# A graph layer and an eight-expert layer on one core: computing a row's two chosen experts from lists of rows

## The chip, the core and the metric

The kernel runs on one core of one Trainium2 chip. The metric is device time in microseconds (us) of one execution. The kernel before was timed three times: median 3614.79 us, lowest 3614.36, highest 3615.37.

The core has engines that run side by side, each with its own list of instructions in a fixed order: TensorE (PE, matmuls; its weight loads are listed as PEld), VectorE (DVE), ScalarE (ACT), GpSimd (POOL) and SyncE (SP, which here only waits, signals and starts transfers). They wait for each other through semaphores. Main memory is HBM; tiles are worked on in SBUF, and matmul results stand in eight PSUM banks.

## The reference

There are 12,500 nodes with 256 values each and 200,000 edges (src, dst), sorted by dst. dst is drawn as 12500 u² with u uniform, so the low rows have by far the most edges.

```python
h = layernorm(x)
agg = segment_sum(h[src], dst)                      # sum of the source rows of each node
z = (1 + eps) * h + agg
z = relu(z @ W1 + b1) @ W2 + b2                     # 256 x 256 each
x = x + relu(layernorm(z + h) * gamma + beta)

xn = layernorm(layernorm(x)) * gamma + beta
logits = xn @ Wr + br                               # 8 experts
top, idx = top_k(logits, 2);  w = softmax(top)      # two of them per row
y = sum over e of w[e] * (gelu(xn @ W1[e] + b1[e]) @ W2[e] + b2[e])   # 256 -> 512 -> 256, w[e] = 0 but for the two
out = x + y
```

## The kernel before

The rows are padded to 12,800, 100 windows of 128 rows. A first stage normalises x and writes it to HBM as `normed_rows`, each row as a pair of f16 halves (high and rest, 512 values, 1 KB). An index stage works out, for each window, the first tile of 128 edges that touches it (`lo_row`) and its number of batches (`nb_row`); a batch is U = 6 tiles.

Then come 25 steps of four windows. A step takes windows a, a+25, a+50 and a+75, with a from 24 down to 0, so each step has one window of the dense quarter; the last step has the densest window of all.

**Edges.** POOL (lines 519 to 538) goes over all batches in order: it waits until one of the G = 4 places of `ring` is free (L527), copies the batch's source numbers (L530) and issues six gathers, each of 128 rows of `normed_rows` into the ring (L534). SP passes on to PE that a batch has landed (L543 to 548). DVE makes a 0/1 matrix per tile, one column per row of the window (L1008). PE sums a batch by six matmuls of 512 columns into the window's PSUM bank (`sum_batches`, L564).

**The chain of a step.** `add_z` (DVE L1040, L1044) forms z from h and the sum; PE transposes it (`turn_z` L601), ACT copies, `gnn1` (L616), ACT relu, `gnn2` (L627), DVE adds the residual. Three layer norms follow (DVE moments, small steps for the reciprocal root, ACT `apply` L860), the transpose of the normalised rows (`turn_x` L639), the router (`route` L650), on DVE the two largest logits, on ACT the gate's tanh (L867), on DVE the eight gate weights `wf` of each row, zero for six of them.

**The experts.** Every expert is computed for all 512 rows of the step. f16 products are made exact by splitting both sides into a high and a rest half, three products each. `expert_in` (L684) makes 128 x 512 results for one quarter of the hidden layer of one expert; `gelu` on ACT is done twice per result, once in f32 (`g32`) and once rounded (`hid_hi`) (L878); DVE takes the difference (`rest_of_gelu` L1191); `expert_out` (L697) makes the 128 x 256 result of one window, with the bias by a product of gates and `b2s` before; DVE multiplies it with the window's gate and adds it to `y` (`add_y` L1199).

**Order.** Nothing is scheduled by a program: `body` writes each engine's order out by hand in 32 slots, one for each expert and hidden quarter, with the second product 5 slots behind (`LAG`). The parts of the chain for the next step and the edge sums are put between the slots (PARTS says after which slots how many batches are summed). The 16 pieces of the expert weights are loaded, scaled and split in the opening step (ACT L906 to 916, DVE L1227 to 1242). The finished `y` is stored by ACT (L889).

Of the kernel before, what the change touches and what calls it, by code (L numbers as in the profile page):

```python
# [9 lines left out]
P = 128  # L23
D, KD = 256, 2
H, KH, E = 512, 4, 8
WPS = 4
# [5 lines left out]
TC = 13  # L32
TPAD = TC * P

NOWHERE = ROWS
U = 6
DIV_BITS = 12
DIV_MUL = (1 << DIV_BITS) // U + 1
assert all(n * DIV_MUL >> DIV_BITS == n // U for n in range(TILES + U + 1))
G = 4  # L40
TCOLS = TILES + U + 1
# [5 lines left out]
ZN = 8  # L47
LAG = 5
NE = E * KH

PARTS = ((12, 2), (14, 1), (16, 1), (18, 1), (20, 1), (22, 1), (25, 1), (28, None))
RSQRT_SEED = float(0x5F3759DF)

# [30 lines left out]
def gnn_moe_kernel(nc, x, src_cols, dst_cols, dst_rows, gW1, gb1, gW2, gb2, geps, ggamma, gbeta,  # L84
                   fgamma, fbeta, fWr, fbr, fW1, fb1, fW2, fb2, out):
    table = nc.dram_tensor("normed_rows", (ROWS, 2 * D), F16, kind="Internal").ap()
    with ExitStack() as ctx:
# [8 lines left out]
        src_idx = sb("src_idx", [P, TCOLS], I32)  # L96
# [3 lines left out]
        lo_row = sb("lo_row", [1, 128], I32)  # L100
        nb_row = sb("nb_row", [1, 128], I32)
        rounds = sb("rounds", [1, 8], I32)
# [3 lines left out]
        iota8 = sb("iota8", [P, 8])  # L106
        zeros16 = sb("zeros16", [P, 512], F16)
# [4 lines left out]
        fgs, fbs = sb("fgs", [P, KD]), sb("fbs", [P, KD])  # L112
        fWrs, fbrs = sb("fWrs", [P, KD, E]), sb("fbrs", [P, E])
        fb1s = sb("fb1s", [P, E * KH])
        fb2s = sb("fb2s", [E, D])
        small = sb("small", [P, 5, 2 * CH])
        iota_k = sb("iota_k", [P, 2, P])

# [3 lines left out]


        with ExitStack() as first:
# [9 lines left out]
            rows_i = fsb("rows_i", [P, TC, P], I32)  # L134
            tmin, tmax = fsb("tmin", [P, TC]), fsb("tmax", [P, TC])
            base_end = fsb("base_end", [P, WINDOWS])
            tnum_i = fsb("tnum_i", [P, TC], I32)
            tnum = fsb("tnum", [P, 2, TC])
            base_i = fsb("base_i", [P, WINDOWS], I32)
            iota_i = fsb("iota_i", [P, P], I32)  # L140
            m1 = fsb("m1", [P, TC, WINDOWS])
            m2 = fsb("m2", [P, TC, WINDOWS])
# [3 lines left out]
            row_f = fsb("row_f", [1, 2, WINDOWS])  # L146
            total = fsb("total", [1, 1])
# [10 lines left out]
            ident_ready = first.enter_context(nc.semaphore("ident_ready"))  # L158
            act_chain = first.enter_context(nc.semaphore("act_chain0"))
# [5 lines left out]
            def _(sp):  # L165
                for u in range(XB):
                    sp.dma_start(xin[u][:], x_chunk[u]).then_inc(x_in[u], 16)
                for dst, source in ((rows_i[:], dst_rows.rearrange("(c p) e -> p c e", p=P)), (dst_i[:], dst_cols),
                                    (src_idx[:], src_cols)):
                    sp.dma_start(dst, source).then_inc(edges_in, 16)  # L170
                for c in range(CHUNKS):
# [6 lines left out]
                    sp.dma_start(table_chunk[c], pair[c % 2][:]).then_inc(pair_out[c % 2], 16)  # L178

# [8 lines left out]
            def _(pool):  # L188
                pool.memset(ident[:], 0.0).then_inc(pool_chain, 1)
                pool.wait_ge(pool_chain, 1)  # L190
                pool.sem_inc(pool_chain, -1)
                pool.affine_select(out=ident[:], in_=ident[:], compare_op=ALU.not_equal, fill=1.0, base=0,
                                   pattern=[[-1, P]], channel_multiplier=1).then_inc(ident_ready, 1)
                pool.iota(tnum_i[:], pattern=[[P, TC]], base=0, channel_multiplier=1)
                pool.iota(base_i[:], pattern=[[-P, STEPS], [STEPS * P, WPS]], base=(STEPS - 1) * P,
                          channel_multiplier=0)
                pool.iota(iota_i[:], pattern=[[1, P]], base=0, channel_multiplier=0)
                pool.memset(zeros16[:], 0.0)
                pool.memset(lo_row[:], 0)
                pool.memset(nb_row[:], 1 << 20).then_inc(pool_const, 1)  # L200
# [15 lines left out]
            def _(act):  # L216
                with nc.allow_non_contiguous_dma(reason="small constants, once"):
# [5 lines left out]
                        (fgs[:], fgamma.rearrange("(k p) -> p k", p=P)), (fbs[:], fbeta.rearrange("(k p) -> p k", p=P)),  # L223
                        (fWrs[:], fWr.rearrange("(k p) e -> p k e", p=P)), (fbrs[:], fbr.partition_broadcast(P)),
                        (fb1s[:], fb1.rearrange("e (j p) -> p (e j)", p=P)), (fb2s[:], fb2),
# [36 lines left out]
            def _(dve):  # L262
                def moments(c0, u):
# [43 lines left out]
                def over_k(a):  # L307
                    return a.unsqueeze(2).broadcast_to([P, TC, WINDOWS])

                def over_t(a):  # L310
                    return a.unsqueeze(1).broadcast_to([P, TC, WINDOWS])
# [1074 lines left out]
```

## Time and profile before

| | |
|---|---|
| median of three runs | 3614.79 us |
| span of the profiled execution | 4460.6 us (the page gives no time of its own beside the span) |
| PE, PEld busy | 74%, 44% of the span |
| DVE, ACT, POOL busy | 45%, 33%, 47% |
| DMA, mean over the span | 72 GB/s |
| read from HBM, written | 289.68 MB, 26.21 MB |

The profiled execution is longer than the timed ones, so durations below belong to the span and not to the median. A busy engine in these views is one with an instruction running; waiting for a semaphore and issuing a DMA from ACT or SP is not counted. Indirect DMAs issued by POOL are counted as POOL's work for the time that POOL makes their descriptors. "Granted clock" is the share of full speed that TensorE's throttle allowed. Names such as `L697` are lines of the kernel before.

### The profile page before, as it was taken

The page shows a single profiled execution, that of the slowest core. Times are in us where ns is not written, and L with a number is a line of the kernel's source. Part 1 is how long each engine was busy: PE and PEld are TensorE (multiplying, and loading weights), DVE is VectorE, ACT ScalarE, POOL GpSimd, SP SyncE. Part 2 cuts the span into 40 slices and gives each one's busy share as a digit, 9 for nine tenths or more (in the row PEclk, how much of TensorE's full clock was granted, in tenths as well). Part 3 has the DMA queues.
Part 4 walks back from the last instruction along what each step waited for, and adds up shares of the span by engine and source line. Part 5 has one row for each costly group of instructions (what it writes and reads, how often), then busy time and mean ns, then how long its engine had stood idle before and what let it go on. Part 6 is the DMA issues. An engine that isn't in the chain of part 4 may idle for free. (4 is left out here: it accounts for less than half of the span.)

```text
span 4460.6 us, 71888 instructions
## 1 busy us (share of the span) xinstructions
PE 3289.1 (74%) x18723; PEld 1977.7 (44%) x18724; DVE 2022.5 (45%) x5139; ACT 1472.6 (33%) x2454; POOL 2079.4 (47%) x2263
## 2 busy tenths in 40 slices
PE   0258878877877867888787878778777787674479
PEld 0024445444544544444454544445444444342256
DVE  7534445444534534544443454444443453442144
ACT  5323234333423423333332332333332332221144
POOL 3662533344354343444534535445445655757710
PEclk9869889889989989988898898888888998886699
DMA  7531221122122122122212212212222322323310
GB/s 224 178 94 32 76 62 46 51 63 66 51 76 70 50 67 60 58 60 69 70 54 74 76 47 80 69 54 80 72 59 75 89 66 78 90 69 89 92 29 10
DMA packets 159733, 320.85 MB, mean 72 GB/s; under 512 B 37728, under 2 KB 95592, under 8 KB 159336
## 3 DMA queue, kind: packets, MB, share of 16 engines
q0 software_dynamic: 92160, 251.78, 19.7%
q10 hardware_dynamic: 39288, 35.57, 2.7%
q1 hardware_dynamic: 27888, 28.68, 2.0%
q8 instruction: 192, 3.15, 0.3%
q14 instruction: 205, 1.68, 0.1%
HBM read 289.68 MB, written 26.21 MB: 71 GB/s over the span
## 5 line engine op out<-in xcount | busy, mean ns | idle before, releaser
L534 POOL DMA_INDIRECT ring<-normed_rows,idx_now x1920 | 1949.8, 1016 | 740.5 <-issue 530.7
L878 ACT ACTIVATE g<-psum,fb1s 128x512 f32<-128x512 f32 x800 | 549.2, 686 | 2444.0 <-ACTq L873 1192.4
L697 PE MATMUL psum<-w2hi,hid_hi 128*128 128x256 f16 x3200 | 918.0, 287 | 220.7 <-PEq L692 130.2
L1199 DVE SCALAR_TENSOR_TENSOR y<-psum,wf,y 128x256 f32<-128x256 f32 x800 | 385.3, 482 | 1316.5 <-DVEq L1196 1158.6
L697 PE MATMUL psum<-w2lo,hid_hi 128*128 128x256 f16 x3200 | 919.4, 287 | 66.8 <-issue 66.2
L697 PE MATMUL psum<-w2hi,hid_lo 128*128 128x256 f16 x3200 | 919.5, 287 | 58.0 <-issue 56.3
L684 PE MATMUL psum<-xThi,w1hi 128*128 128x512 f16 x1600 | 651.5, 407 | 234.7 <-PEq L680 82.7
L1191 DVE TENSOR_TENSOR hid_lo<-g,hid_hi 128x512 f16<-128x512 f32 x800 | 549.1, 686 | 441.1 <-DVEq L1190 307.1
L530 POOL COPY idx_now<-src_idx 128x6 int32 x320 | 76.9, 240 | 1366.8 <-POOLq L528 1365.0
L564 PE MATMUL psum<-ring,onehot 128*128 x1902 | 516.9, 413 | 251.1 <-PEq L560 154.0
L684 PE MATMUL psum<-xThi,w1lo 128*128 128x512 f16 x1600 | 651.6, 407 | 12.0 <-issue 11.5
L684 PE MATMUL psum<-xTlo,w1hi 128*128 128x512 f16 x1600 | 648.4, 405 | 7.5 <-issue 7.4
L878 ACT ACTIVATE hid_hi<-psum,fb1s 128x512 f16<-128x512 f32 x800 | 543.3, 679 | 0.0
L697 PEld LDWEIGHTS psum<-w2hi,hid_hi 128*128 128x128 f16 x3200 | 327.3, 102 | 394.4 <-issue 292.7
L697 PEld LDWEIGHTS psum<-w2lo,hid_hi 128*128 128x128 f16 x3200 | 327.1, 102 | 198.1 <-issue 95.0
L564 PEld LDWEIGHTS psum<-ring,onehot 128*128 x1902 | 188.0, 102 | 506.8 <-issue 351.6
L1008 DVE TENSOR_TENSOR onehot<-iota_k,dst_f 128x768 f32 x317 | 293.8, 958 | 221.0 <-DVEq L1005 145.6
L697 PEld LDWEIGHTS psum<-w2hi,hid_lo 128*128 128x128 f16 x3200 | 328.6, 103 | 130.6 <-issue 78.8
L684 PEld LDWEIGHTS psum<-xThi,w1hi 128*128 128x128 f16 x1600 | 166.3, 104 | 415.1 <-issue 311.4
L684 PEld LDWEIGHTS psum<-xTlo,w1hi 128*128 128x128 f16 x1600 | 165.2, 103 | 233.8 <-issue 70.0
L684 PEld LDWEIGHTS psum<-xThi,w1lo 128*128 128x128 f16 x1600 | 163.2, 102 | 145.9 <-issue 47.0
L601 PE MATMUL psum<-ident,z 128*128 128x128 f32 x200 | 46.6, 356 | 117.3 <-PEq L598 93.8
(125 smaller groups left out, 2263.4 us busy)
## 6 DMA issues: line engine op xcount, KB each, us to landing
ring<-normed_rows,idx_now POOLq DMA_INDIRECT x1920
xin<-in_x SPq DMA_DIRECT2D x10, 1280.0 KB, 9.4
normed_rows<-pair SPq DMA_DIRECT2D x10, 1280.0 KB
xw<-in_x ACTq DMA_DIRECT2D x25, 512.0 KB
out<-y ACTq DMA_DIRECT2D x25, 512.0 KB
g<-in_ffn_W ACTq DMA_DIRECT2D x16, 512.0 KB
rows_i<-in_dst_rows SPq DMA_DIRECT2D x1, 832.0 KB, 14.2
dst_i<-in_dst_cols SPq DMA_DIRECT2D x1, 785.0 KB, 11.9
```

Of the source, the lines that this page charges most:

```text
L530: pool.tensor_copy(idx_now[:, g, :], src_idx[:, bass.ds(at, U)]).then_inc(pool_step, 1)
L534: pool.indirect_dma_start(ring[:, (g * U + j) * 2 * D:(g * U + j + 1) * 2 * D], None, table, bass.IndirectOffsetOnAxis(ap=idx_now[:, g, j: ...
L564: ins = pe.matmul(agg(bank), onehot[:, bass.ds(at + j * P, P)], ring[:, bass.ds(row + j * 2 * D, 2 * D)], start=False, stop=False)
L601: ins = pe.transpose(bank[:, k * D + i * P:k * D + (i + 1) * P], z[:, 2 * p + i, k * P:(k + 1) * P], ident[:])
L684: ins = pe.matmul(f1(c), w[:, e, k, c * P:(c + 1) * P], v[s][:, k, :], start=(n == 0), stop=(n == 3 * KD - 1))
L697: ins = pe.matmul(f2(tb), v[e % 2][:, k, cols], w[:, e, k, :], start=(n == 0), stop=(n == 3 * KH - 1))
L878: ins = act.activation(dst, f1(c), ACT.Gelu, bias=fb1s[:, e * KH + c:e * KH + c + 1], scale=1.0 / WSCALE)
L1008: dve.tensor_tensor(onehot[:, bass.ds(to, U * P)].rearrange("p (t e) -> p t e", t=U), iota_k[:, half, :].unsqueeze(1).broadcast_to([P, U, P]),
L1191: dve.tensor_tensor(hid_lo[e % 2][:, c, :], g32[:, c, :], hid_hi[e % 2][:, c, :], ALU.subtract).then_inc(lo_ready, 1)
L1199: ins = dve.scalar_tensor_tensor(out=y[s][:, tb, :], in0=f2(tb), scalar=wf[s][:, tb, e:e + 1], in1=y[s][:, tb, :], op0=ALU.mult, op1=ALU.add)
```

## The change

Only the two chosen experts of each row are computed. For this the rows are sorted into a list for each expert, in HBM.

- **Lists.** `routed_rows` (`xs`) holds for each expert a stretch of CAP rows; a row is 272 values: the normalised row, its eight gates and its node number. For each step PE counts by 0/1 products how many rows before a row chose the same expert (`rank_rows`), DVE turns that into places (`places`), and POOL scatters the four windows twice, once for each choice: eight indirect DMAs of 128 rows (`send`).
- **Tiles.** Where an expert's list has 128 new rows, they make a tile. DVE writes up to NT = 8 tiles per step into a table (`pick_tiles`); ACT loads them back (`load_tile`), PE transposes them, ACT and DVE split them, PE multiplies with the weights of the expert whose number is read from the table into a register (`expert_in`, `expert_out`), the gelu is done once, ACT scales by the gate (`scale_out`), and POOL adds the 128 finished rows to `out` by an indirect DMA that accumulates in memory (`add_tile`). `out` was stored before with the graph layer's result. POOL waits for each addition before it goes on (`tile_added`). After the last step the lists are padded and 23 more tiles follow (TAIL).
- **Order.** Tiles start in step FFN_FROM = 3; the weights are prepared in steps 1 and 2. POOL works in sections, one per step: first the gathers of that step (`gather_rounds`, in rounds of eight batches), then eight times add, send, wait.
- **Edges.** A batch has U = 3 tiles, the ring holds G = 8. Windows are walked in order, from the highest rows to the lowest, four neighbours a step. If a window's first batch is the one that the window before ended with, it is not fetched again but summed from the ring (`held`). The source numbers of a batch are loaded by SP (`fetch`).

The diff, cut to what the steps below speak of:

```diff
-U = 6
-G = 4
+U = 3
+G = 8
+BEHIND = 2
+RW = 272
+NT = 8
+TAIL = 23
+FFN_FROM = 3
...
-            with pool.Fori(0, n_rounds):
-                for g in range(G):
-                    with pool.If(pool.snap(left) <= 0):
...
-                    pool.wait_ge(batch_used, 1)
...
-                    for j in range(U):
-                        pool.indirect_dma_start(
...
+            def gather_rounds(b):
...
+                    with pool.Fori(0, n):
+                        for g in range(G):
+                            pool.wait_ge(idx_in[g], 16)
+                            pool.sem_inc(idx_in[g], -16)
+                            for j in range(U):
+                                pool.indirect_dma_start(
...
+            def send(n):
+                i, j = n // 2, n % 2
+                pool.indirect_dma_start(xs, bass.IndirectOffsetOnAxis(ap=pos[:, j, i:i + 1], axis=0),
+                                        rows[:, i, :], None).then_inc(sent, 16)
+            def add_tile(q):
+                pool.wait_ge(ys_ready, 1)
+                pool.sem_inc(ys_ready, -1)
+                pool.indirect_dma_start(out, bass.IndirectOffsetOnAxis(ap=node[:, q:q + 1], axis=0),
+                                        ys[:, q, :], None, compute_op=ALU.add).then_inc(added, 16)
+            def tile_added(tiles_so_far):
+                pool.wait_ge(added, tiles_so_far * 16)
+                pool.sem_inc(ys_free, 1)
+            def rows_and_tiles(b):
+                for n in range(2 * WPS):
+                    add_tile(n)
+                    if n == 0:
+                        pool.wait_ge(pos_ready, 1)
+                        pool.sem_inc(pos_ready, -1)
+                    send(n)
+                    tile_added((b - FFN_FROM - 1) * NT + (n + 1))
...
+            with pool.Fori(FFN_FROM + 1, STEPS + 1) as b:
+                gather_rounds(b)
+                rows_and_tiles(b)
+            for m in range(NT + TAIL):
+                add_tile(m % NT)
+                tile_added((STEPS - FFN_FROM) * NT + m + 1)
...
-                        ins = pe.matmul(f1(c), w[:, e, k, c * P:(c + 1) * P], v[s][:, k, :],
+            def expert_in(m):
+                pe.reg_load(expert, tab[0:1, 1, m:m + 1])
+                at = pe.snap(pe.snap(expert, min_val=0, max_val=E - 1) * (KD * H))
...
+                for c in range(KH):
...
+                        for w, v in ((w1hi, xhi), (w1lo, xhi), (w1hi, xlo)):
+                            ins = pe.matmul(f1(m)[:, c * P:(c + 1) * P], w[:, bass.ds(at + (k * H + c * P), P)],
+                                            v[:, k * P:(k + 1) * P], start=(n == 0), stop=(n == 3 * KD - 1))
...
+            def load_tile(m):
+                act.reg_load(at_row, tab[0:1, 0, m:m + 1])
...
+                act.dma_start(tile_in[:, m % NT, :], xs[bass.ds(at, P), :]).then_inc(tile_dma[m % NT], 16)
...
-                for dst in (g32[:, c, :], hid_hi[e % 2][:, c, :]):
-                    ins = act.activation(dst, f1(c), ACT.Gelu, bias=fb1s[:, e * KH + c:e * KH + c + 1],
+                for c in range(KH):
+                    ins = act.activation(g32[m % 2][:, c * P:(c + 1) * P], f1(m)[:, c * P:(c + 1) * P], ACT.Gelu,
...
+                act.activation(hid_hi[m % 2][:], g32[m % 2][:], ACT.Identity).then_inc(g_ready, 1)
...
+            def scale_out(m):
...
+                act.wait_ge(ys_free, 1)
...
+                act.activation(ys[:, m % NT, :], f2, ACT.Copy, scale=tile_flat[:, bass.ds(gate, 1)])
+                act.activation(node[:, m % NT:m % NT + 1], tile_in.bitcast(I32)[:, m % NT, AT_ID:AT_ID + 1],
+                               ACT.Copy).then_inc(act_chain, 1)
...
+                if n == 31 and not (isinstance(b, int) and b + 1 < FFN_FROM):
+                    pick_tiles(NT, True)
```

POOL, in the loop over the batches of the kernel before; `ISA` rows are waits and register steps, and these rows stand four times in a round, once for each place of the ring:

```order
L522 ISA
L524 TENSOR_LOAD lo_row
L525 REGISTER_ALU
L525 TENSOR_LOAD nb_row
L521 UNCONDITIONAL_BRANCH
L529 ISA
L530 COPY idx_now<-src_idx 128x6
L534 DMA ring<-normed_rows,idx_now 128x512 x6
L537 ISA
L521 COMPARE_AND_BRANCH
```

POOL, in one section of the changed kernel (lines of the changed kernel; `out<-ys,node` is the addition, `routed_rows<-rows,pos` the scatter of rows to the lists):

```order
L600 TENSOR_LOAD rounds
L602 COMPARE_AND_BRANCH
L603 UNCONDITIONAL_BRANCH
L608 DMA ring<-normed_rows,idx_now 128x512 x24
L603 REGISTER_ALU
L603 COMPARE_AND_BRANCH
L602 UNCONDITIONAL_BRANCH
L620 DMA out<-ys,node 12800x256
L614 DMA routed_rows<-rows,pos 106368x272
L624 ISA
L620 DMA out<-ys,node 12800x256
L614 DMA routed_rows<-rows,pos 106368x272
```

Before, POOL's queue held gathers alone, and the wait for a free place of the ring stood before each batch. Now the gathers of a step stand in rounds of 24, the copy of the numbers is gone, and behind them stand eight additions and eight scatters, each pair with a wait (`L624 ISA`), before the next section's gathers.

PE, at the start of a step of the kernel before: the first slot of expert work, the router, and the begin of the second slot:

```order
L684 MATMUL psum<-xThi,w1hi 128x512
L684 MATMUL psum<-xThi,w1lo 128x512
L684 MATMUL psum<-xTlo,w1hi 128x512
L684 MATMUL psum<-xThi,w1hi 128x512
L684 MATMUL psum<-xThi,w1lo 128x512
L684 MATMUL psum<-xTlo,w1hi 128x512
L650 MATMUL psum<-fWrs,xT 128x8 x8
L684 MATMUL psum<-xThi,w1hi 128x512
```

PE, in a step of the changed kernel, from slot 2 on: the transpose of a tile, that of z, the counting products, and the first of the 24 products of a tile's first layer:

```order
L817 MATMUL psum<-ident,tile_in 128x128 x2
L745 MATMUL psum<-ident,z 128x128 x4
L805 MATMUL psum<-both,lower 128x32
L807 MATMUL psum<-both,ones 128x24
L807 MATMUL psum<-both,ones 128x16
L807 MATMUL psum<-both,ones 128x8
L809 MATMUL psum<-both,ones 128x8 x4
L821 TENSOR_LOAD tab
L829 ISA
L829 MATMUL psum<-xhi,w1hi 128x128
L829 REGISTER_ALU
L829 MATMUL psum<-xhi,w1lo 128x128
```

The products of an expert's first layer go from 512 columns to 128, and each group of three has two register steps before or in it, since the place of the weights is read from the table. The tile's work stands in the same queue as z's transposes and the edge sums, so each waits for what stands before it.

## Rows read from the trace of the kernel before

**Rows 1.** The page: span, and busy us, share and instructions of each engine.

```profile
span 4460.6 us, 71888 instructions
PE 3289.1 (74%) x18723; PEld 1977.7 (44%) x18724; DVE 2022.5 (45%) x5139; ACT 1472.6 (33%) x2454; POOL 2079.4 (47%) x2263
```

**Rows 2.** Stretches: length, busy us (count) of each engine, clock, DMA share, GB/s.

```profile
150.00:317.00 167.00, 65.45 (x211) 32.19 (x212) 62.98 (x137) 37.23 (x53) 118.14 (x127) 0.72 0.51 145
317.00:463.00 146.00, 118.26 (x685) 70.38 (x684) 71.02 (x191) 55.21 (x94) 52.50 (x59) 0.92 0.17 49
3912.00:4225.00 313.00, 186.02 (x902) 98.85 (x900) 95.34 (x214) 55.33 (x94) 200.58 (x227) 0.74 0.29 83
4100.00:4225.00 125.00, 57.78 (x224) 26.65 (x225) 21.64 (x46) 12.18 (x21) 88.23 (x104) 0.63 0.32 92
```

**Rows 3.** Line 867, ACT: duration min/median/max in ns, first and last start.

```profile
L867 ACT ACTIVATE tanh<-gap x25: 205/205/206, 317.5 to 4369.8; 128x4 f32<-128x4 f32 x25
```

**Rows 4.** The page's groups: out<-in, shapes, count, busy us, mean ns, idle before.

```profile
L878 ACT ACTIVATE g<-psum,fb1s 128x512 f32<-128x512 f32 x800 | 549.2, 686 | 2444.0 <-ACTq L873 1192.4
...
L697 PE MATMUL psum<-w2hi,hid_hi 128*128 128x256 f16 x3200 | 918.0, 287 | 220.7 <-PEq L692 130.2
L1199 DVE SCALAR_TENSOR_TENSOR y<-psum,wf,y 128x256 f32<-128x256 f32 x800 | 385.3, 482 | 1316.5 <-DVEq L1196 1158.6
...
L684 PE MATMUL psum<-xThi,w1hi 128*128 128x512 f16 x1600 | 651.5, 407 | 234.7 <-PEq L680 82.7
L1191 DVE TENSOR_TENSOR hid_lo<-g,hid_hi 128x512 f16<-128x512 f32 x800 | 549.1, 686 | 441.1 <-DVEq L1190 307.1
```

**Rows 5.** Timeline of PE around 1502 us: start, duration, engine, line, operation.

```profile
1502.37 0.10 PEld L697 LDWEIGHTS psum<-w2hi,hid_lo 128*128 128x128 f16 x1
1502.48 0.27 PE L697 MATMUL psum<-w2hi,hid_lo 128*128 128x256 f16 x1
...
1502.59 0.38 PE L684 MATMUL psum<-xThi,w1hi 128*128 128x512 f16 x1
...
1502.80 0.38 PE L684 MATMUL psum<-xThi,w1lo 128*128 128x512 f16 x1
```

**Rows 6.** POOL's gathers by line and on the page; its waits (us, times, longest).

```profile
L534 POOL DMA_INDIRECT ring<-normed_rows,idx_now x1920: 942/946/2012, 152.3 to 4271.7; - x192
...
L534 POOL DMA_INDIRECT ring<-normed_rows,idx_now x1920 | 1949.8, 1016 | 740.5 <-issue 530.7
...
POOL idx_now L530 <- POOLq L528: 1365.0, 126, 47.7
```

**Rows 7.** Timeline in the densest window; in brackets idle time before and releaser.

```profile
4152.51 0.97 POOL L534 DMA_INDIRECT ring<-normed_rows,idx_now  x1 [0.80 <-POOLq L532]
...
4158.90 0.94 POOL L534 DMA_INDIRECT ring<-normed_rows,idx_now  x1 [0.30 <-issue]
...
4160.84 0.97 POOL L534 DMA_INDIRECT ring<-normed_rows,idx_now  x1 [0.80 <-POOLq L532]
...
4162.14 2.72 PE L564 MATMUL psum<-ring,onehot 128*128 x6 [5.61 <-PEq L560]
```

**Rows 8.** Timeline of the opening step: first z, first expert product, a later z.

```profile
237.23 0.48 DVE L1040 SCALAR_TENSOR_TENSOR z<-hw,opeps,psum 128x256 f32<-128x256 f32 x1 [4.83 <-DVEq L1039]
...
302.69 0.59 PE L684 MATMUL psum<-xThi,w1hi 128*128 128x512 f16 x1 [4.57 <-DVE xTlo L1121]
...
349.60 0.48 DVE L1040 SCALAR_TENSOR_TENSOR z<-hw,opeps,psum 128x256 f32<-128x256 f32 x1 [0.35 <-DVEq L1039]
```

**Rows 9.** Timeline around 1508 us: a gelu on ACT and its follower on DVE.

```profile
1508.30 0.68 ACT L878 ACTIVATE hid_hi<-psum,fb1s 128x512 f16<-128x512 f32 x1
...
1509.33 0.69 DVE L1191 TENSOR_TENSOR hid_lo<-g,hid_hi 128x512 f16<-128x512 f32 x1 [1.17 <-DVEq L1190]
```

**Rows 10.** Timeline of the opening: two successive weight pieces on ACT.

```profile
157.94 1.06 ACT L936 ACTIVATE w1hi<-g 128x1024 f16<-128x1024 f32 x1 [2.44 <-ACTq L935]
...
160.98 1.06 ACT L936 ACTIVATE w1hi<-g 128x1024 f16<-128x1024 f32 x1 [1.98 <-ACTq L935]
```

More of the change, by code:

```diff
@@ L369, in _ @@
[L369 to L374 removed]
+                W1 = slice(1, WINDOWS)
+                lo, hi, keep, new, tmp0 = (row_f[:, n, 0:WINDOWS] for n in range(5))
+                dve.tensor_copy(lo, psum[0:1, 1, 0:WINDOWS])
@@ new lines, in _ @@
+                dve.tensor_scalar(col_row[:, 0:WINDOWS], hi, float(U), None, ALU.mult)
+                dve.tensor_copy(new_row[:, 0:WINDOWS], new)
+                for n in range(2):
+                    dve.memset(sums[:, n, 0:64], 0.0)
+                dve.tensor_copy(sums[:, 0, 64:64 + WINDOWS], new).then_inc(chain, 1)
+                settle()
+                for n in range(7):
+                    dve.tensor_tensor(sums[:, (n + 1) % 2, 64:64 + WINDOWS], sums[:, n % 2, 64:64 + WINDOWS],
+                                      sums[:, n % 2, 64 - (1 << n):64 + WINDOWS - (1 << n)], ALU.add).then_inc(chain, 1)
+                    settle()
@@ L492, in gnn_moe_kernel, with steps @@
+        shift_step = shift0[:].rearrange("p (a i) -> p i a", i=WPS)
+        stage = [ys[:, 4 * n:4 * n + 4, :].rearrange("p a n -> p (a n)") for n in range(2)]
         block = ctx.enter_context(nc.Block())
-        def steps(eng, first_step, body, ffn_only):
+        def steps(eng, first_step, body, tail):
             first_step()
-            body(1, 0, True, False)
-            with eng.Fori(0, (STEPS - 3) // 2) as j:
+            body(1, 0)
+            body(2, 1)
+            with eng.Fori(0, (STEPS - 5) // 2) as j:
@@ L543, in _ @@
+            for g in range(G - BEHIND):
+                fetch(g)
+            sp.sem_inc(batch_used, BEHIND - 1)
             with sp.Fori(0, n_rounds) as n:
@@ L948, in body @@
                         gate_tanh()
-                    if n == 6 and not first:
-                        store_y(b - 2, 1 - s)
+                    if not prepares(b):
+                        tiles(n)
                     if n == 2:
@@ L974, in ffn_only @@
[L974 to L986 removed]
+                        copy_xT(1, mB, mB_free)
@@ L988, in _ @@
+            steps(act, first_step, body, tail)
         @block.vector
         def _(dve):
-            place, tile = dve.alloc_register("place"), dve.alloc_register("tile")
-            dve.reg_mov(place, 0)
-            left, now = dve.alloc_register("left"), dve.alloc_register("now")
-            def open_window(k, half):
-                dve.reg_load(tile, lo_row[0:1, bass.ds(k, 1)])
-                dve.reg_load(left, nb_row[0:1, bass.ds(k, 1)])
-                dve.tensor_scalar(iota_k[:, half, :], iota16[:], base[:, bass.ds(k, 1)], None, ALU.add).then_inc(chain, 1)
+            spare, tile, left, now = (dve.alloc_register(n) for n in ("spare", "tile", "left", "now"))
@@ L1262, in first_step, with body @@
                 add_z(1)
-                split_xT(0, 0)
-                split_xT(1, 0)
+                affine_rows()
                 onehots(6, 0)
-            def experts(n, s, first):
-                if not (first and n < LAG):
-                    e, tb, before = second_product(n)
-                    add_y(e, tb, 1 - s if before else s)
-                if n < NE:
-                    rest_of_gelu(n // KH, n % KH)
-            def body(b, s, first, last):
-                for n in range(NE):
-                    experts(n, s, first)
+            def body(b, s):
+                last = is_last(b)
+                for n in range(SLOTS):
                     if n == 0:
```

1131 lines of the change are left out of this document (674 added, 457 removed).

## The prediction

> **What bounds the kernel now.** I read the page first, then the stretches, then the groups, then single rows. Of the span of 4460.6 us PE is busy 74% and POOL under half [rows 1]. The stretch table shows what this means in one step (317 to 463 us): PE 118 of 146 us at a granted clock of 0.92, every other engine about half or less [rows 2]. The gate's tanh runs once per step, 25 times from 317.5 to 4369.8 us, so a step lasts 168.8 us on average [rows 3]. The groups say what PE does: the eight experts for every row, three groups of 3200 matmuls and three of 1600, one of each shown [rows 4]. Their true price is the spacing of neighbours in a dense run: 0.11 us for 256 columns, 0.21 us for 512 [rows 5]. A step has 384 of the first and 192 of the second, 42 + 41 = 83 us at full clock, half of the step. So PE bounds nearly every step. POOL does not: it waited 1365 us for a free batch [rows 6]. It bounds one place, the window with the most edges (3912 to 4225 us, a step of 313 us). There one batch of six gathers takes 8.33 us, PE has its six matmuls done in 2.7 us and waits 5.6 us [rows 7], and the clock is down to 0.63 [rows 2].
>
> **What the change does to each engine.** All times are of the profiled execution, whose own time I take as its span, since nothing around it is shown; the median of the runs is 3614.79 us, 0.810 of it. I come back to that ratio.
>
> PE. 25 steps of 83 us go; 199 tiles of 128 rows come (8 in each of 22 steps, 23 at the end). A tile has 24 matmuls of 128 columns, 13 of 256 and two transposes. At the spacings above (128 columns taken as half of 0.11) that is 1.3 + 1.4 + 0.4 = 3.2 us at 2.4 GHz (with the roundings), 6.4 us at 1.2 GHz. A weight load alone stands with 0.10 us [rows 5]; if it sets the pace of the narrow matmuls, a tile costs 1.1 us more, which is nothing where another engine rules and 31 x 1.1 = 34 us at the end. I leave that to the range. A step's expert work falls from 83 to 26 us. The edge sums stay: 522 new batches of three tiles plus one held batch per window, 1866 matmuls against 1902.
>
> ACT and DVE. Before, a step has 64 passes of 0.68 us on ACT and 32 x (0.69 + 0.48) us on DVE [rows 4]. A tile asks ACT for four narrow gelus, one copy of 512, two of about 256 and one tiny one; between 0.2 us for 4 elements [rows 3] and 0.69 us for 512 I take 1.3 + 0.7 + 0.9 + 0.2 = 3.1 us, 25 us a step instead of 44. DVE falls from 37 to about 9 us a step, and gains some 30 small dependent instructions for the list.
>
> POOL. The gathers fall from 1920 to 66 rounds of 24, 1584 (522 batches rounded up to rounds; I counted batches and rounds by the kernel's own rule from the reference's edges). One costs 1.016 us and 0.30 us of idle time before the next, 1.32 us [rows 6, 7]. New on its queue are 200 row scatters and 207 accumulating scatters. Neither stands in the trace; the nearest row is the gather of about as many bytes, so 1.32 us each to issue. Then POOL itself waits until the addition has landed. From the start of a batch's last gather to the first matmul that reads it pass 3.24 us [rows 7], a signal by way of SP included. The add and the send behind it take 2.64 us of that, so with a landing like a gather's the wait is 0.6 us; an addition also reads its destination, and I take 1.0 us. Bounds: nothing, and 4 us (two such transfers in series). An add with its send and wait is 3.6 us, 29 us for a step's eight.
>
> That wait has company behind it: all later gathers are queued behind it on POOL, and PE's sums wait for those. The ring holds eight batches, so PE is covered for that long.
>
> **A floor under the step.** With PE's bulk gone, what is late next is the chain from one step to the next: sum, z, two products, three normalisations, transpose, route, next z. The opening step shows it nearly bare: z at 237.23, the first expert matmul at 302.69, tanh at 317.5 [rows 3], the last z of the next step at 349.60 [rows 8]. That is 112 us, of which the experts fill some 20, so 92 us. The tiles of the step are written into the same in-order engines. If they hide wholly, 92; if every tile's serial path is exposed, 92 + 8 x 5.5 = 136. The 5.5 us: product 1.3, gelu and copy 2.0, next tile's high half 0.45, low half 0.4, and four hand-overs of about 0.35 (one row ends at 1508.98 and its follower starts at 1509.33 [rows 9]). I take 118: ACT's 25 us exposed, PE's and DVE's beside them.
>
> **The sum.** First gather at 152 us as before [rows 6]: the index stage has fewer blocks and a longer tail of small steps, and I put that at nothing (10 us either way). First tanh 302 instead of 317: the weight pieces, one per 3.04 us [rows 10], leave the opening. Two steps without tiles, the weights hidden behind the chain: 2 x 95 = 190. Fourteen steps at 118: 1652; POOL needs only 40 gathers x 1.32 + 29 = 82 us in them. The last nine POOL sections carry 38 of the 66 rounds, because the order now runs from sparse to dense rows, four neighbouring windows a step: 912 x 1.32 = 1204, 72 adds at 3.6 = 259, and 10 us per step in which the ring is empty or full: 1553. After the last gather: the rest of the chain 80, the last step's slots 60, 23 tiles at 5.5 = 127, ends 10: 277. Together 302 + 190 + 1652 + 1553 + 277 = 3974 us.
>
> To the runs: if all shrinks alike, 3974 x 0.810 = 3220. If POOL's issue does not shrink (313 us before, 1463 after) and the rest does, that rest has the ratio (3615 - 313) / (4461 - 313) = 0.796, and I get 1463 + 2511 x 0.796 = 3462. No row decides between them; I take the middle, **3340 us**, with 3180 to 3500 as this case's own range. Before, PE bound nearly everything; afterwards the chain bounds half and POOL half.
>
> **Rivals.**
>
> Tiles hide beside the chain. For: all engines are under half busy by the sums above. Against: ACT's and PE's order is fixed and every tile changes engine six times. A floor of 95 takes off 14 x 23 = 322 us: 3652, which is 2960 to 3200 us; about 3080.
>
> PE at half clock, the slower side. For: where PE waits, the granted clock is down, 0.72 in the opening (65 of 167 us busy) and 0.63 in the dense window, against 0.92 in a full step [rows 2]. After the change PE works some 26 us on tiles and 25 on the rest of 118, nearer to the opening than to the full step. Against: the bare chain above was read at that lower clock already, and tile products come in runs. Price: 3.2 us a tile. It decides if it lies on the chain: 14 x 26 = 358, about 110 in the lighter of the last nine steps, 31 x 3.2 = 100 at the end: 4540, or 3680 to 3910; about 3790. The Trainium skill, TensorE: Matmul & The Clock Gate, Part 1, says the same from the other side: the throttled state is the default and activity lifts it. The trace agrees with the direction (0.63 and 0.72 against 0.92), and no row here shows a tile's mix.
>
> The addition lands late. Price: POOL's wait grows by w. In the middle steps 82 + 8w stays under 118 until w = 4.5 us, in the last nine it costs 72w, at the end 31 x (w - 3.2). It makes the kernel slower than before from w of about 5 us, an addition seen 8.7 us after its start; at 7 us I get 5 x 215 us more than at 2, some 3900 us in the runs. For: nothing in the trace adds in memory. Against: gathers of the same bytes are seen within 3.24 us. The Trainium skill, DMA: Bandwidth & Descriptors, section Anatomy of one DMA, speaks against the change: most of a transfer's fixed time is the receipt for the last write, heaviest where the target is HBM, and this POOL stands still for that receipt 207 times. No run here shows it for an addition.
>
> The edge order saves nothing: a held batch is fetched again. Then 1920 gathers or more, 440 us on POOL, half of it in the dense steps: about 3520.
>
> **How the numbers follow.** Forecast 0.55; tiles hidden 0.17; half clock 0.15; late addition 0.10; no saving 0.03. Of these the first two and the last are faster than before, and a small part of the others. 0.2% is about what a measurement of this kernel tells from no change: 7 us to either side, little among cases this far apart. Faster 0.74, same 0.04, slower 0.22. The range 3030 to 3770 reaches the middle of the hidden case below and all but the centre of the half clock above.
>
> **What would show it.** POOL: 1584 gathers, 407 scatters, their issue near 1.3 us, the wait behind an add near 1 us. Steps (tanh to tanh): about 95, then flat near 118, then rising above 300 in the last two, where PE waits for gathers. PE busy under half. A flat part near 95 or 140 speaks for the first or second rival; a wait of over 5 us on POOL for the third. Wrong altogether if POOL idles in the last five steps, or if the flat part follows the count of gathers.

## The result and the profile after

The changed kernel takes 3687.22 us (median of 4 runs, 3685.35 to 3693.59), the kernel before 3614.57 us in the same comparison. The ratio is 1.021, 95% interval 1.0196 to 1.0226: slower by 2%. Forecast was 3340 us.

The execution whose rows the prediction read (4460.6 us) was 23% longer than any timed run of that kernel, at a mean granted clock of 0.878; the trace of another one, called base trace here and taken as the first experiment, spans 3618.5 us at 0.955, and the two kernels are compared by that.

The page of the changed kernel: span, busy time of each engine, and the granted clock in 40 slices.

```profile
span 3691.9 us, 68387 instructions
...
PE 1965.6 (53%) x11843; PEld 1253.9 (34%) x11844; DVE 1487.2 (40%) x4759; ACT 985.2 (27%) x2429; POOL 2147.7 (58%) x2020
...
PEclk9966688787887777888788777777676585555789
```

It answers to [rows 1]: PE's busy time fell by 1324 us against [rows 1] and by 1035 against base trace (3001.0), POOL's rose by 57 against base trace (2091.1). The tanh (L1016) stands at 246.5 for the first time and at 3472.2 for the last, against 294.6 and 3527.7 in base trace. Stretches of the two kernels, cut at the first, the 17th and the 25th tanh (columns as in [rows 2]). Base trace first:

```profile
295.00:2282.00 1987.00, 1834.28 (x11746) 1190.24 (x11745) 1178.81 (x3052) 878.07 (x1487) 1114.85 (x1228) 0.99 0.28 79
2282.00:3528.00 1246.00, 1020.66 (x6183) 635.46 (x6181) 622.66 (x1563) 439.15 (x743) 813.38 (x898) 0.91 0.31 88
3528.00:3618.00 90.00, 84.30 (x590) 57.68 (x588) 39.40 (x78) 36.67 (x58) 0.00 (x0) 0.99 0.04 13
```

The changed kernel:

```profile
246.00:1954.00 1708.00, 1023.69 (x6447) 690.20 (x6446) 800.67 (x2673) 535.90 (x1327) 958.17 (x899) 0.80 0.37 95
1954.00:3472.00 1518.00, 768.58 (x4054) 440.24 (x4052) 492.79 (x1515) 276.56 (x713) 1015.55 (x993) 0.69 0.38 98
3472.00:3692.00 220.00, 134.03 (x1217) 101.82 (x1217) 38.92 (x106) 82.08 (x249) 67.08 (x46) 0.89 0.31 54
```

The opening gains 48 us (first tanh), the first 16 steps gain 279, the last 8 lose 272, and the end loses 130. Before, the first 16 steps are flat at 124 us with PE busy 92% of them. After, a step grows from 82 us to 337 with the count of gathers, and POOL is the busiest engine of the last 8.

POOL after, by line, from its first gather (155 us) to the end of its last (3418 us): busy us, mean ns, idle time before and what ended it. These rows answer to [rows 6].

```profile
L608 POOL DMA_INDIRECT ring<-normed_rows,idx_now x1584 | 1557.3, 983 | 883.8 <-issue 460.6 <-POOLq L606 416.5 <-POOLq L619 3.4
L620 POOL DMA_INDIRECT out<-ys,node x168 | 271.1, 1614 | 284.8 <-POOLq L619 241.1 <-issue 25.9 <-ACTq L1057 17.8
L614 POOL DMA_INDIRECT routed_rows<-rows,pos x192 | 197.2, 1027 | 89.0 <-issue 56.7 <-POOLq L619 17.8 <-POOLq L639 11.8
```

And in base trace, whole span:

```profile
L534 POOL DMA_INDIRECT ring<-normed_rows,idx_now x1920 | 1951.1, 1016 | 740.4 <-issue 443.2 <-POOLq L532 253.1 <-POOLq L528 42.3
L530 POOL COPY idx_now<-src_idx 128x6 int32 x320 | 87.5, 273 | 528.0 <-POOLq L528 527.1
```

The busy column alone misleads. A queue is also taken while it goes from one gather to the next ("issue", 0.3 us each; six of the 1394 such gaps after are longer, 38 us together) and while it waits for its own copy (L532) or its own addition. Before, POOL was taken 1951 + 443 + 253 + 88 = 2735 us of the 3292 from its first gather to its last, and free 527. After, the gathers take 1557 + 461 = 2018, the row scatters 197 + 57 = 254, the additions 271 + 26 = 297, and 241 go in waits before the next addition: 2810 us of the 3262. In 417 it waits for a batch's source numbers (L606), which SP loads once PE has used up a place of the ring. 717 us have come off, 792 have come on. Two additions and their neighbours in the step of 2210 us:

```profile
2257.24 1.38 POOL L614 DMA_INDIRECT routed_rows<-rows,pos  x1 [0.31 <-issue]
2260.18 1.57 POOL L620 DMA_INDIRECT out<-ys,node  x1 [1.55 <-POOLq L619]
2262.05 0.98 POOL L614 DMA_INDIRECT routed_rows<-rows,pos  x1 [0.30 <-issue]
2264.95 1.58 POOL L620 DMA_INDIRECT out<-ys,node  x1 [1.92 <-POOLq L619]
...
2276.01 0.99 POOL L608 DMA_INDIRECT ring<-normed_rows,idx_now  x1 [2.78 <-POOLq L606]
2277.30 0.96 POOL L608 DMA_INDIRECT ring<-normed_rows,idx_now  x1 [0.30 <-issue]
```

From one addition to the next pass 4.8 us (2260.18 to 2264.95; the median of 183 such spacings is 4.78), of which 1.6 to 1.9 us POOL stands still. All gathers of the next step stand behind eight of these.

### The profile page after: what moved, and what is told of

Its sections match the earlier page's. It is cut to its first block and busy times, and to the rows that moved or that the text cites. A ratio compares the mean times of both kernels' runs of the same rounds, so it can differ in the third digit from the quotient of the medians.

```text
span 3691.9 us, 68387 instructions
## 1 busy us (share of the span) xinstructions
PE 1965.6 (53%) x11843; PEld 1253.9 (34%) x11844; DVE 1487.2 (40%) x4759; ACT 985.2 (27%) x2429; POOL 2147.7 (58%) x2020
## 5 line engine op out<-in xcount | busy, mean ns | idle before, releaser
L608 POOL DMA_INDIRECT ring<-normed_rows,idx_now x1584 | 1557.3, 983 | 883.8 <-issue 460.6
L620 POOL DMA_INDIRECT out<-ys,node x207 | 331.9, 1604 | 420.1 <-POOLq L619 371.1
L1221 DVE TENSOR_TENSOR onehot<-iota_k,dst_f 128x384 f32 x622 | 348.6, 560 | 399.7 <-DVEq L1218 391.2
L829 PE MATMUL psum<-xhi,w1hi 128*128 128x128 f16 x1656 | 399.8, 250 | 203.5 <-PEq L824 202.2
L829 PE MATMUL psum<-xlo,w1hi 128*128 128x128 f16 x1656 | 392.5, 245 | 0.0
L829 PE MATMUL psum<-xhi,w1lo 128*128 128x128 f16 x1656 | 389.5, 243 | 0.5
L1460 DVE TENSOR_TENSOR hid_lo<-g,hid_hi 128x512 f16<-128x512 f32 x207 | 143.6, 694 | 369.6 <-DVEq L1459 367.2
L846 PE MATMUL psum<-w2hi,hid_hi 128*128 x828 | 253.7, 306 | 1.8 <-PEq L843 0.2
L846 PE MATMUL psum<-w2lo,hid_hi 128*128 x828 | 252.7, 305 | 0.0
L846 PE MATMUL psum<-w2hi,hid_lo 128*128 x828 | 251.1, 303 | 0.0
```

Of the source, the lines that this page charges most:

```text
L608: pool.indirect_dma_start(ring[:, (g * U + j) * 2 * D:(g * U + j + 1) * 2 * D], None, table, bass.IndirectOffsetOnAxis(ap=idx_now[:, g, j: ...
L620: pool.indirect_dma_start(out, bass.IndirectOffsetOnAxis(ap=node[:, q:q + 1], axis=0), ys[:, q, :], None, compute_op=ALU.add).then_inc(add ...
L829: ins = pe.matmul(f1(m)[:, c * P:(c + 1) * P], w[:, bass.ds(at + (k * H + c * P), P)], v[:, k * P:(k + 1) * P], start=(n == 0), stop=(n == ...
L846: ins = pe.matmul(f2, v[m % 2][:, k * P:(k + 1) * P], w[:, bass.ds(at + k * D, D)], start=False, stop=(k == KH - 1 and v is hid_lo))
L1221: dve.tensor_tensor(onehot[:, bass.ds(to, U * P)].rearrange("p (t e) -> p t e", t=U), iota_k[:, half, :].unsqueeze(1).broadcast_to([P, U, P]),
L1460: dve.tensor_tensor(hid_lo[m % 2][:], g32[m % 2][:], hid_hi[m % 2][:], ALU.subtract).then_inc(lo_ready, 1)
```

## The experiments

Theory A: POOL's one queue (gathers, scatters, additions, and the wait for each addition) is the bound in the second half of the changed kernel and near it before. Rivals: the chain of a step, PE at a low clock, the rows' transfer, the order of windows alone.

**base_trace.** The kernel before, unchanged.

> The kernel before once more, for a trace whose span agrees with the timed runs (the trace read for the prediction spans 4460.6 us, the runs take 3614). Theory A (the one execution read was long in the stretches where PE works, and the change's own work costs the same in both): span near 3610, the steps from tanh to tanh near 133 us instead of 169, gathers near 0.95 us with 0.3 us between as in both traces so far, the dense step still near 300 us since gathers bound it. Rival B (everything in that execution was longer by one ratio, as the prediction had it): every row shorter by 0.81, the gathers near 0.8 us and the dense step near 253 us.

Measured: 3620.55 us (one run), span 3618.5. The tanh row and the dense step:

```profile
L867 ACT ACTIVATE tanh<-gap x25: 205/205/207, 294.6 to 3527.7; 128x4 f32<-128x4 f32 x25
...
3107.00:3400.00 293.00, 175.27 (x898) 96.22 (x898) 94.09 (x214) 55.16 (x94) 211.26 (x238) 0.74 0.32 94
```

Steps of 120 to 128 us in the flat part and 135 on average, not 169; the dense one 293 us against 313 in [rows 2]; gathers 1016 ns in both. Theory A holds: what was long in the other execution were stretches where PE works. POOL's gathers were the same in both, and so was the median of an expert product of 256 columns (273 ns). What the other execution has more is idle time that nothing in the profile ends ("issue"). PE's two largest such waits there (us, times, longest), and its only one in base trace:

```profile
PE psum L697 <- issue: 207.6, 238, 5.5
PE psum L564 <- issue: 83.2, 76, 13.6
...
PE psum L564 <- issue: 2.2, 9, 0.3
```

ACT and DVE have such waits too. Of the 842 us between the two spans, PE was busy 288 longer, at the lower clock, and idle 554 longer. What stopped the engines in that execution stays open.

**no_addition.** The addition leaves POOL's queue, with its wait.

```diff
-                    add_tile(n)
...
-                    tile_added((b - FFN_FROM - 1) * NT + (n + 1))
...
+                act.dma_start(tiles_out[bass.ds(number, 1), :, :].rearrange("o p d -> p (o d)"),
+                              ys[:, m % NT, :]).then_inc(ys_free[m % NT], 16)
```

> The finished tiles are stored by ACT, each to a place of its own, and are not added to the output: the sum over the experts is left out. POOL's queue then holds gathers and row scatters alone. Theory A (POOL's one queue of gathers, scatters, additions and the wait for each addition sets the steps from about the tenth on): the additions took 332 us and their waits 371 us of it; the steps of 110 to 150 us fall by 20 to 32 us each, the time to about 3250 us (3150 to 3350). Rival B (the chain of a step sets the middle steps, POOL only the last four): the middle steps stay at 100 to 120 us, the last four fall by 32 us each, about 3550 us. Rival C (the wait for the addition is hidden wholly): within 20 us of 3687.

Measured: 3385.31 us, ratio to before 0.937 (0.9356 to 0.9391). The first 16 steps, and the last 8:

```profile
252.00:1842.00 1590.00, 1021.25 (x6445) 689.63 (x6444) 796.99 (x2667) 534.74 (x1327) 799.85 (x794) 0.82 0.35 102
1842.00:3179.00 1337.00, 754.90 (x4054) 432.51 (x4052) 491.00 (x1513) 275.54 (x713) 909.11 (x928) 0.73 0.40 111
```

They took 1708 and 1518 us. The time is above A's range (3150 to 3350) and below B (3550): the late steps fall by 23 us each as A said, the middle ones stop near 100, so there something other than the additions holds them, the chain by A's and B's account. So both bounds are near each other in the middle. Rival C is out.

**gathers_between.** Same work; the three gathers of a batch stand between an addition and its wait. For this the first round of the next step's gathers is drawn forward, the scatters stand ahead of all additions, and there are 16 buffers for finished tiles instead of 8.

```diff
-                gather_rounds(b)
-                rows_and_tiles(b)
+            def section(b, u, first=False, last=False):
+                done = (b - FFN_FROM - 1) * NT
+                gather_rounds(b, 1)
...
+                for n in range(NT):
+                    if not last:
+                        gather_batch(n)
+                    if n > 0:
+                        tile_added(done + n)
+                    add_tile(u * NT + n)
```

> Same work and same result as the changed kernel; after each addition POOL issues the three gathers of a batch (the first round of the next step) before it waits for that addition, with 16 instead of 8 buffers for finished tiles. Only the wait goes: 371 us in all, about 18 us a step. Theory A (POOL's queue sets the steps from the tenth on): waits on POOL behind an addition under 60 us in all, steps from the tenth on shorter by 10 to 18 us, about 3430 us (3350 to 3530). Rival B (the chain sets the middle steps): only the last four gain, about 3610 us. Rival C (it is the additions' landing in memory, which gathers beside them slow down): landing above the 3.8 us of now, no gain.

Measured: 3439.05 us, ratio 0.953 (0.9514 to 0.9545), where A said 3430. Its timeline on POOL, an addition between gathers:

```profile
2251.76 0.95 POOL L603 DMA_INDIRECT ring<-normed_rows,idx_now  x1 [0.30 <-issue]
2253.01 1.62 POOL L625 DMA_INDIRECT out<-ys,node  x1 [0.30 <-issue]
2254.94 0.99 POOL L603 DMA_INDIRECT ring<-normed_rows,idx_now  x1 [0.30 <-issue]
...
2258.73 1.29 POOL L603 DMA_INDIRECT ring<-normed_rows,idx_now  x1 [0.30 <-POOLq L601]
```

No row here waits longer than 0.30 us. Up to the last tanh a single addition is left whose wait the trace puts down as it did the 241 us in the changed kernel:

```profile
POOL out L625 <- POOLq L624: 0.9, 1, 0.9
```

The 241 us of waits are gone and the time falls by 248, four fifths of the 302 that taking out the whole addition is worth. The buffers aren't the reason: in the changed kernel ACT waited for a free one 4 times, 2.8 us in all. That the gathers come earlier was not tested apart from the wait. With the wait hidden, the changed kernel is faster than the kernel before.

**products_twice.** The first layer's products of each tile made twice.

```diff
-                for c in range(KH):
+                for c in [c for c in range(KH) for _ in range(2)]:
```

> Each of the 24 products of a tile's first layer is made twice over (the second pass starts the sum afresh, so the result is the same). PE's work grows by 207 x 24 products, 0.25 us busy and about 0.06 to 0.11 us apart: 300 to 550 us of PE. Theory A (POOL's queue sets the steps): most of it lies beside POOL's work; 23 tiles at the end pay 1.5 to 2.5 us each, the time grows by 50 to 120 us. Rival (PE at a low granted clock sets the steps): it grows by at least 250 us, above 3930 us, the granted clock stays under 0.8.

Measured: 3794.80 us, 108 more (ratio 1.051, 1.048 to 1.053). The same three stretches:

```profile
247.00:2008.00 1761.00, 1124.38 (x9135) 811.74 (x9134) 804.08 (x2673) 534.45 (x1327) 956.81 (x897) 0.82 0.36 92
2008.00:3544.00 1536.00, 829.15 (x5590) 512.27 (x5588) 493.12 (x1517) 275.90 (x713) 1014.82 (x994) 0.72 0.38 97
3544.00:3797.00 253.00, 161.15 (x1961) 137.94 (x1961) 39.34 (x106) 79.94 (x249) 67.58 (x46) 0.90 0.27 47
```

PE is busy 101, 61 and 27 us more, and they last 53, 18 and 33 us more (31 tiles in the end, 1.1 us each). In the middle half of the added work shows, so PE's work lies on the chain there in part; in the last 8 steps, where the loss is, less than a third does. PE is not the bound there, and the rival's 250 us or more did not come.

**spread_order.** Each step takes one dense window and three neighbours of the rest.

```diff
-            pool.iota(base_i[:], pattern=[[-P, WINDOWS]], base=(WINDOWS - 1) * P, channel_multiplier=0)
+                pool.iota(base_step[:, :, 0:1], pattern=[[-P, STEPS], [0, 1]], base=(STEPS - 1) * P, channel_multiplier=0)
+                pool.iota(base_step[:, :, 1:WPS], pattern=[[3 * P, STEPS], [-P, 3]], base=(STEPS + 2) * P,
+                          channel_multiplier=0)
```

> Same work and result as the changed kernel in another order of windows: each step takes one window of the dense quarter (from row 3072 down to 0) and three neighbours of the other rows (from row 3200 up), so the edges are spread over the steps. Fewer batches are held over: 571 batches and 72 rounds of 24 gathers instead of 522 and 66. Theory A (POOL's one queue sets the time wherever it has more than some 100 us a step): POOL's work grows by 144 gathers x 1.27 = 183 us, its idle time for a full ring (416 us) and the chain behind the last gathers fall; the last two steps (298 and 337 us) fall to about 160 and 260, the middle ones rise from 107 to 115 or 120; in all 3560 to 3660 us. Rival B (the order from sparse to dense alone costs the gain; POOL's waits do not matter): about 3400 us, middle steps unchanged near 107.

Measured: 3570.58 us, ratio 0.988 (0.9864 to 0.9903). Steps of 112 to 127 us in the middle, 167 and 270 for the last dense ones, and 87 between the last two tanhs. Theory A's sum (3560 to 3660) holds, with 144 gathers more than in the changed kernel; rival B (3400) is out.

**spread_between.** Both together.

> The spread order of windows together with the gathers issued between an addition and the wait for it. Theory A (POOL's queue is the bound in nearly every step once its load is spread): opening 155, POOL 1728 x 1.27 + 200 x 1.3 + 176 x 1.9 = 2790, after the last gather 240: 3190 us if POOL never waits, 3190 to 3320 expected, POOL busy above 70% of the span. Rival B (the chain of a step with its tiles sets the middle steps near 100 us and the last gathers the rest): no better than the gathers between additions alone, 3430 us.

Measured: **3311.12 us**, ratio 0.917 (0.9155 to 0.9189), where A said 3190 to 3320. The two gains add up: 248 + 117 = 365 against 376. Its waits on POOL up to the last tanh (us in total, times, longest):

```profile
POOL ring L606 <- issue: 470.0, 1542, 0.4
POOL ring L606 <- POOLq L604: 91.2, 138, 16.4
POOL routed_rows L622 <- issue: 50.6, 166, 0.3
POOL out L628 <- issue: 44.2, 145, 0.3
```

POOL waits for a batch's numbers, and so for a place in the ring, 91 us instead of 416: its queue is nearly full from end to end. This is the version to keep.

**half_gather.** 512 bytes a row instead of 1 KB.

```diff
-                                    ring[:, (g * U + j) * 2 * D:(g * U + j + 1) * 2 * D], None, table,
+                                    ring[:, (g * U + j) * 2 * D:(g * U + j) * 2 * D + D], None, half_rows,
```

> Each gather fetches 128 rows of 512 bytes instead of 1 KB (from another view of the same table, so the sums are of other values); nothing else is changed. Theory A (what a gather costs is POOL's time to issue it, about 0.95 us and 0.3 us before the next, whatever the bytes): POOL busy on the gathers within 3% of 1557 us and the time within 1% of 3687 us. Rival (the rows' transfer from memory paces the gathers): the steps bound by gathers shrink by a quarter to a half, the time falls by 200 us or more.

Measured: 3689.96 us against 3687.22, and on the page:

```profile
L609 POOL DMA_INDIRECT ring<-normed_rows,idx_now x1584 | 1554.3, 981 | 879.2 <-issue 436.3
```

Half the bytes change neither a gather (981 ns against 983) nor the time. What a gather costs here is its issue on POOL.

**before_no_experts.** The old kernel without its experts.

```diff
             def gelu(e, c):
+                return
...
```

The products on PE and the sums on DVE are left out in the same way.

> The kernel before with all expert work left out (both products, gelu, the difference and the weighted sum): what remains is the graph layer, the norms, the router and the gates, in the old order of windows. It is the floor that taking away expert work alone could reach. Theory A (with PE's bulk gone POOL's gathers pace the steps): 1920 x 1.27 us between 155 us and the end of the gathers, 2590 us, and some 110 us behind: about 2700 us, steps near 100 us with the count of gathers showing in them. Rival B (the chain of a step paces them): steps flat near 90 us except the dense ones, about 2550 us.

Measured: 2965.29 us, ratio 0.821 (0.8196 to 0.8223), above both expectations. A was right in kind and used the wrong unit: a batch takes 8.33 us [rows 7], not 6 x 1.27, and 320 x 8.33 = 2666 between the first gather at 147 and the end of the gathers at 2908 accounts for nearly all of it. The gathers, and POOL's wait for a free place:

```profile
L534 POOL DMA_INDIRECT ring<-normed_rows,idx_now x1920: 942/946/1872, 146.7 to 2907.5; - x192
...
POOL idx_now L530 <- POOLq L528: 20.3, 3, 12.4
```

Of the 527 us that POOL was free before, 20 are left. So taking away all expert work could win 650 us at most, as long as the gathers stayed as they were.

**plain_scatter.** The finished rows are written over, not added.

```diff
-                                        ys[:, q, :], None, compute_op=ALU.add).then_inc(added, 16)
+                                        ys[:, q, :], None).then_inc(added, 16)
```

> The finished rows overwrite the rows of the output instead of being added to them: the same indirect DMA with the same bytes and the same wait, but memory isn't read first; the sum over the experts is left out. In the changed kernel an addition lands 3.8 us after its start (3.6 to 5.5), one add, scatter and wait takes 4.78 us. Theory A (what POOL waits for is the end of any indirect write to memory, not the adding): landing 3.3 us or more, the waits behind it near 371 us, the time within 1.5% of 3687 us (3640 to 3700). Rival (the adding makes the landing late, as the third rival of the prediction has it): landing near 2.6 us, waits below 150 us, some 3470 us as with the gathers between additions.

Measured: 3523.03 us, ratio 0.975 (0.9726 to 0.9773). The line of the transfer, and its landing, first in the changed kernel:

```profile
L620 POOL DMA_INDIRECT out<-ys,node x207: 1552/1578/2207, 533.3 to 3681.0; - x104
...
DMA to landing us min/median/max: 3.6/3.8/5.5
```

and here:

```profile
L620 POOL DMA_INDIRECT out<-ys,node x207: 965/969/1480, 532.2 to 3511.1; - x104
...
DMA to landing us min/median/max: 2.4/2.4/4.5
```

Adding in memory costs 0.6 us more on POOL and lands 1.4 us later than writing the same rows. That is 164 us of the time, more than half of the 302. Theory A (3640 to 3700) was wrong in this point, and the rival (3470) said too much: part of what POOL waits for is the end of any write, a good part is the adding.

## Why the prediction was wrong

**The step that failed** is the one headed "To the runs". It made a sum of 3974 us from the rows of one execution and then shrank it, by 0.810 as a whole or by 0.796 beside POOL's share. The changed kernel's trace spans 3691.9 us, 0.93 of that sum, and its run took 3693.59: from a span to its run nothing shrinks. The ratio belonged to that one execution of the old kernel, whose steps took 169 us on average where base trace has 135. Those 34 us a step, 816 in all, are the excess of that execution, idle time without a releaser and PE's work at a lower clock, and the scaling credited the changed kernel with them. The trace that the prediction read had a sign of it: idle time of PE before expert products put down to "issue" (207.6 us at L697, shown under base_trace), where base trace has none at that line. Unshrunk, the sum said slower by 10% against 3615 us; the kernel is slower by 2%. So the scaling took off 634 us where 282 were too many, and the terms, being too long, hid part of its error: that is luck.

**The terms of the sum** held better than its scaling. In the units of the sum:

| stretch | predicted | measured |
|---|---|---|
| to the first tanh | 302 | 246 |
| 16 steps (2 x 95 and 14 x 118) | 1842 | 1708 |
| to the last tanh (1553 and 80) | 1633 | 1518 |
| the end (60, 127, 10) | 197 | 220 |

- PE: its busy time fell by 1035 us against base trace; PE is busy 53%, "under half" was missed by little. The tiles are 207: the 199 of the prediction leave out the eight in the last step's slots, which its sum has as time (60 us).
- The floor: steps without tiles take 82 and 87 us (95 predicted), and tiles add some 17 us, not 23: with the waits out of the way (gathers_between) the 14 steps with tiles take 101 us each. That is nearer to the first rival's case, tiles hiding beside the chain at 95 us, than to 118; its price in the runs fell with the same scaling.
- The flat part is not flat: the 14 middle steps grow from 97 us with 34 gathers to 127 with some 60. "If the flat part follows the count of gathers" was one of the prediction's own signs that it is wrong altogether. It had POOL at 82 us in a step of 118; in the changed kernel POOL is taken nearly all of such a step.
- The tail: a tile takes 5.6 us (ACT's scaling at 3600.14 and 3605.74) against 5.5, and here it is bare:

```profile
3600.14 0.47 ACT L1051 ACTIVATE ys<-psum,tile_in 128x256 f32<-128x256 f32 x1 [0.31 <-ACTq L1050]
...
3605.74 0.47 ACT L1051 ACTIVATE ys<-psum,tile_in 128x256 f32<-128x256 f32 x1 [0.26 <-ACTq L1050]
```

- The narrow products: 24 take 1.9 us in the tail at a granted clock of 0.96 (median, first start to last), between the 1.3 taken and the 2.4 of the bound.
- Gathers: 1584 at 1.27 us from one to the next (1.32 taken). Scatters to the lists: 1.32 us as taken.
- The additions: 4.78 us for an addition, its scatter and its wait, where 3.6 was taken. The wait is 1.6 to 1.9 us, not 1.0, and the addition itself 1.6, not 1.0. That is 9 us a step. The third rival had the mechanism (an addition that lands late, with POOL's queue standing behind it); the size measured is smaller than the 5 us that it needed by itself.
- The last steps wait for gathers, as forecast: in the last two (2837 to 3472 us) PE stands 309 of 635 us before its edge sums.

```profile
PE psum L703 <- PEq L699: 309.1, 103, 42.9
```

**What the rows did not make one see.** [rows 1] showed POOL under half of a long execution, and [rows 6] 1365 us of waiting; in a run of 3615 us the wait is 527 us, and POOL is taken 2735 us, so it was the next bound all the while: without experts 2965 us, 650 below the time of the runs. What came off POOL's queue (717 us) is no more than what went on (792), and the runs show that this decides the sign: with the wait hidden or the addition gone the kernel is faster than before. The end is a loss beside it, 220 us where base trace has 90; it was foreseen (197), it stays at 210 to 221 with the addition gone or its wait hidden, and no run here takes it apart.

**The half clock.** The granted clock fell from 0.955 over the span of base trace to 0.766, as that rival said. The Trainium skill, TensorE: Matmul & The Clock Gate, Part 1, says that activity lifts the clock; the traces agree: 0.99 where PE is busy 92% (base trace, first 16 steps), 0.69 where it is busy 51% (the changed kernel's last 8). These are means over the two levels, 1.2 and 2.4 GHz. The rival's price did not come: PE was not the bound of the late steps (products_twice), and most tiles ran at the upper level. The trace's record of the granted clock has the 24 products of the first layer wholly at 2.4 GHz in 127 of 207 tiles (median 1.9 us) and wholly at 1.2 GHz in 34 (2.4 us), the 12 of the second layer in 153 (1.2 us) and in 27 (2.3 us). A tile's two layers at the lower level thus cost 1.7 us more, where 3.2 was taken for a tile. The first layer of two tiles, at about the lower and at the upper level (length, PE, PEld, clock):

```profile
1510.00:1513.00 3.00, 2.74 (x24) 2.46 (x24) 0.54 0.52 90
1527.00:1530.00 3.00, 2.09 (x24) 1.73 (x24) 1.00 0.18 49
```

On the wait for an addition, the Trainium skill, DMA: Bandwidth & Descriptors, section Anatomy of one DMA, says that the receipt of the last write makes up most of a transfer's fixed time; the trace agrees that the wait is there (landing 3.8 us), and plain_scatter shows that 1.4 us of it belong to the adding.

## What to carry to other kernels

Before a duration is scaled from a profiled execution to timed runs, look whether the span of that execution is the time of a run; if it is not, no ratio mends it, and only a trace of an ordinary execution gives the steps. Count how long an in-order queue is taken, with its issue gaps and its waits for its own work, not how long it is busy: the engine that comes second by that count decides what the removal of the first is worth. A wait put behind a transfer costs the queue all that stands behind it; three gathers between addition and wait gave back 248 us without less work.

## What the runs showed of the hardware

An indirect DMA that adds to memory takes 1.58 us of POOL and lands after 3.8 us; one that writes the same 128 rows of 1 KB takes 0.97 us and lands after 2.4. A gather of 128 rows takes 0.98 us of POOL for 1 KB a row and for 512 bytes alike. One execution of the old kernel ran 23% longer than the others with the same gathers on POOL.
